# Front, full steps and last steps of a fused four-layer kernel put in another order

### What does this kernel compute?

```python
# 0: conditional bottleneck, weights made per sequence from cond
w_down = down_project * (cond @ down_gamma) + cond @ down_beta
w_up = up_project * (cond @ up_gamma) + cond @ up_beta
x = x + (relu(x @ w_down) @ w_up + x)
# 1: low-rank weight per sequence
U = (cond @ W_dec + b_dec).reshape(B, 257, 30)
x = x + x @ (U[:, :-1] @ V) + U[:, -1] @ V
# 2: attention over the 16 heads of each token, q = k = v
kx = modulated_linear(x, cond)              # style, product, demodulation
A = softmax(kx_h @ kx_j.T / 4)              # 16 x 16 for each token
x = x + modulated_linear(A @ kx, cond)
# 3: six branches joined, then an MLP with LayerNorm
h = ln(ln(x) * pw_g[ids] + pw_b[ids]) * cp_g[c] + cp_b[c]
t, s = ln(x) * tm_g[c] + tm_b[c], ln(x) * ms_g[m] + ms_b[m]
mem, noi, res = x + net(cond), x + net(c64), x + net(fs)   # three small networks
x = x + ln(silu(concat(w * (h, t, mem, noi, res, s)) @ W1 + b1) @ W2 + b2)
```

### What was edited?

Chunk 1's keys get a tile of their own (`kx_1`, which is `hnT`). In `fill`, TensorE does the first key projection ahead of chunk 1's up product, turns chunk 2 before chunk 1's key projection, and does chunk 2's up product at the end of `fill`; the hidden layer of the small networks comes later and their output moves into step 0. GpSimd makes all eight demodulations before the networks' part. In the first steps half of the value blocks go from ScalarE to VectorE, and key blocks are split differently between steps. In the full steps the u sums stand ahead of the transposes of x2T, and ScalarE makes four key blocks before it copies `gtm`. In the last steps, the whole attention of chunk 7 up to its last transposes comes ahead of the MLP (`hidden(4)`) of chunk 6, products and outputs of chunk 6 are ordered differently, and the last `hid_last` is made in two halves. The core of the diff:

```diff
@@ -152,14 +152,15 @@
         sq = x1r[:, :, :].rearrange("p l (k o) -> p l k o", k=2)
         rows = flat(pwgb[0:B, :, :])[:, 0:6 * D].rearrange("p (r j) -> p r j", r=6)
         rows2 = h1[0:B, :, :]
-        mx = es_f32[:, 0:384].rearrange("p (m a b) -> p m a b", m=3, a=2)
-        mth = es_f32[:, 384:768].rearrange("p (m a b) -> p m a b", m=3, a=2)
+        mx = flat(x2k[:, :, :])[:, 0:384].rearrange("p (m a b) -> p m a b", m=3, a=2)
+        mth = flat(x2k[:, :, :])[:, 384:768].rearrange("p (m a b) -> p m a b", m=3, a=2)
         mvec = xn[0:B, 0:3, :]
         mvT = flat(x2T[:, :, :])[:, 0:384].rearrange("p (m a b) -> p m a b", m=3, a=2)
         tsrc = xn[:, 3, :]
-        tparts = flat(x2k[:, 0:2, :]).bitcast(BF16)[:, 0:3 * D].rearrange("p (s j) -> p s j", s=3)
+        tparts = flat(gtm[:, :, :]).bitcast(BF16)[:, 0:3 * D].rearrange("p (s j) -> p s j", s=3)
         b1_row = h1[B:2 * B, 3, :]
         xT_1 = attnT
+        kx_1 = hnT
         x0_1 = av[:, :, :].rearrange("p h s -> p (h s)").rearrange("p (a n) -> p a n", a=2)
 
...
@@ -346,9 +347,10 @@
                 after(sp, d_kt, p - 1, 16)
                 for f in range(2):
                     sp.dma_start(k_dram[:, 8 * f:8 * f + 8].rearrange("b d h s -> (d h) b s"),
-                                 kx[:, f, :].rearrange("p (b s) -> p b s", s=S)).then_inc(d_kw, 16)
+                                 (kx_1 if p == 1 else kx)[:, f, :].rearrange("p (b s) -> p b s", s=S)).then_inc(d_kw, 16)
                 after(sp, d_vt, p - 1, 16)
-                sp.dma_start(v_dram.rearrange("(f d) h b s -> (d h) f (b s)", f=2), kx[:, :, :]).then_inc(d_vw, 16)
+                sp.dma_start(v_dram.rearrange("(f d) h b s -> (d h) f (b s)", f=2), (kx_1 if p == 1 else kx)[:, :, :]
+                             ).then_inc(d_vw, 16)
 
             def load_keys(p):
...
@@ -515,9 +519,8 @@
                                      ).then_inc(gs_dem, 1)
 
             gp.wait_ge(vs_ss, 1)
-            demodulation(0, 4)
+            demodulation(0, NC)
             networks()
-            demodulation(4, NC)
 
...
@@ -742,11 +746,11 @@
             def networks_hidden():
 
                 pe.wait_ge(s_late, LATE)
-                pe.wait_ge(vs_u, 4)
+                after(pe, v_kx, 0)
                 for m, (name, s) in enumerate(zip(MLPS, (condT, c64T, fsT))):
                     for a in range(2):
                         q = 64 * (2 * m + a)
-                        ins = mm(pk[:, q:q + 64], mw1[name][:, 128 * a:128 * a + 128], s, start=True, stop=True)
...
@@ -914,28 +918,36 @@
                 after(pe, a_act0, 1)
                 u_sums(0, x0)
                 v_sums(0)
+                pe.wait_ge(vs_ss, 1)
+                for z in range(3):
+                    mm(ph[:, 0:512], ident[:, :], flat(kwT[:, :, :]), start=True, stop=True)
+                after(pe, v_ys, 0)
+                proj(ph, kwT, ys, p_kx)
                 after(pe, v_x1, 0)
                 up(1)
-                after(pe, v_ys, 0)
-                pe.wait_ge(vs_ss, 1)
-                proj(ph, kwT, ys, p_kx)
                 u_sums(1, x0_1)
                 v_sums(1)
-                networks_hidden()
+                after(pe, d_x, 2, 16)
                 after(pe, v_x1, 1)
+                turn(P01, xin, p_xT)
                 after(pe, v_ys, 1)
                 proj(P23, kwT, xT_1, p_kx)
-                networks_out()
-                after(pe, d_x, 2, 16)
-                after(pe, v_kx, 1)
-                turn(P23, xin, p_xT)
                 after(pe, a_xT, 2)
                 down(2, xT)
+                networks_hidden()
+                after(pe, v_kx, 1)
+                up(2)
 
             def step(n, a, p, v, d, e):
                 if d is not None:
                     after(pe, v_p1, d)
                     quarter_turns(1, p_eT1)
+                if e is not None and first(e):
+                    pe.wait_ge(s_gain, 2 * 16)
+                    after(pe, g_oh, e)
+                    after(pe, v_kx, a - 1)
+                    gain(P23, D, p_tg)
...
@@ -986,6 +998,9 @@
                     after(pe, a_bk0, v, 8)
                     after(pe, a_av0, v - 1)
                     scores(0, p_s0)
+                if a == 2:
+                    after(pe, v_x0, 2, 2)
+                    u_sums(2, x0)
                 if e is not None:
                     after(pe, v_hid, e)
                     outputs(0)
@@ -995,30 +1010,40 @@
                     after(pe, v_sub0, min(d + 1, NC - 1))
                     after(pe, a_av1, d)
                     gain(pk, D, p_tg)
-                if a is not None:
+                if a is not None and a > 2:
                     after(pe, a_hnT, a - 4)
                     up(a)
+                if first(v):
+                    after(pe, a_bk1, v, 8)
+                    scores(1, p_s1)
+                    v_sums(2)
+                    networks_out()
+                if d is not None and first(d):
+                    pe.wait_ge(vs_row, 1)
+                    after(pe, g_ao, d)
+                    proj(ph, owT, attnT, p_o)
                 if v is not None:
                     after(pe, v_p0, v)
                     if v > 1:
                         after(pe, a_gtm, v - 1)
                     quarter_turns(0, p_eT0)
-                if d is not None:
-                    if first(d):
-                        pe.wait_ge(vs_row, 1)
+                if first(v):
+                    after(pe, v_ys, 2)
+                    proj(P23, kwT, ys, p_kx)
+                if d is not None and not first(d):
                     after(pe, g_ao, d)
-                    after(pe, v_yn, d - 1, 4)
-                    proj(ph, owT, attnT, p_o)
-                if v is not None:
+                    if a is None:
+                        proj(P01, owT, attnT, p_o)
+                    else:
+                        after(pe, v_yn, d - 1, 4)
+                        proj(ph, owT, attnT, p_o)
+                if v is not None and not first(v):
                     after(pe, a_bk1, v, 8)
                     scores(1, p_s1)
+                if a is not None and a > 2:
+                    u_sums(a, x0)
                 if d is not None:
                     after(pe, v_x0, min(d + 3, NC - 1), 2)
-                    if first(d):
-                        pe.wait_ge(s_gain, 2 * 16)
-                        after(pe, g_oh, d)
-                        gain(P23, D, p_tg)
-                        after(pe, a_gtm, d)
                     after(pe, v_x2, d, 2)
                     after(pe, a_hnT, d - 1)
                     for j in range(NT):
@@ -1026,21 +1051,20 @@
                             q = D * j + 128 * f
                             ins = tr(P23[:, q:q + 128], x2T[:, f, 128 * j:128 * j + 128], ident[:, :])
                     ins.then_inc(p_x2k, 1)
-                if a is not None:
-                    u_sums(a, x0)
                 if v is not None:
                     after(pe, a_et0, v)
                     after(pe, a_bv0, v, 8)
                     values(0, p_av0)
-                if a is not None:
+                if a is not None and a > 2:
...
@@ -1101,20 +1127,18 @@
                 after(pe, a_et0, v)
                 after(pe, a_bv0, v, 8)
                 values(0, p_av0)
-                after(pe, v_p1, v)
-                quarter_turns(1, p_eT1)
-                after(pe, a_osb0, v)
-                quarter_turns(0, p_back0)
-                after(pe, v_yn, d - 1, 4)
-                hidden(4, x2T, p_hx, start=True)
                 after(pe, a_et1, v)
                 after(pe, a_bv1, v, 8)
                 values(1, p_av1)
+                after(pe, a_osb0, v)
+                quarter_turns(0, p_back0)
+                after(pe, a_osb1, v)
+                quarter_turns(1, p_back1)
+                after(pe, v_yn, d - 1, 4)
+                hidden(4, x2T, p_hx, start=True)
                 after(pe, v_xn, d, 4)
                 after(pe, a_gtm, d)
                 turn(P01, xn, p_xnT)
-                after(pe, a_osb1, v)
-                quarter_turns(1, p_back1)
 
             def step_d7(d, e):
...
@@ -1128,16 +1152,17 @@
                 after(pe, v_tT, e)
                 hidden(2, tT, p_ht)
                 after(pe, v_sT, e)
+                hidden(10, xnT, p_hs)
                 after(pe, v_hn, e, 4)
                 turn(P23, h1_6, p_hnT)
                 after(pe, a_av0, d)
                 after(pe, a_av1, d)
                 after(pe, g_ao, d)
                 proj(pk, owT, attnT, p_o)
-                hidden(10, xnT, p_hs)
                 after(pe, v_hT, e)
                 after(pe, g_oh, d)
                 gain(P01, D, p_tg)
+                hidden(0, hnT, p_hid, stop=True)
                 after(pe, a_hnT, e)
                 after(pe, v_x2, d, 2)
                 for j in range(NT):
@@ -1145,19 +1170,19 @@
                         q = D * j + 128 * f
```

(144 more changed lines are left out.)

67 lines of the change are left out of this document (44 added, 23 removed).

### What does the profiler show before the change?

How to read it: one execution, slowest core, us unless ns; L and a number is a source line. 1 busy time by engine, 2 the same in 40 slices (tenths; PEclk the granted TensorE clock), 3 DMA queues, 4 the chain that set the end, 5 groups by cost and what they waited for, 6 DMA issues and landing times.

```text
span 505.7 us, 10186 instructions
## 1 busy us (share of the span) xinstructions
PE 430.8 (85%) x4182; PEld 270.8 (54%) x4182; DVE 336.5 (67%) x635; ACT 276.1 (55%) x414; POOL 172.2 (34%) x146
## 2 busy tenths in 40 slices
PE   6995846768489998999999899999997799869994
PEld 4795514636355566556655565565554446524442
DVE  1456454675948778877886887488747577773747
ACT  1110125594479549846984798479739746612110
POOL 3003940069802413243223414232413243234242
PEclk9998777689679999999999999999999899998989
DMA  7649399544883637571967093524546041143001
GB/s 244 250 119 234 115 253 318 144 128 100 246 218 95 168 125 190 169 220 55 230 186 210 26 273 91 163 70 145 135 117 171 2 121 46 49 125 83 1 22 62
DMA packets 74438, 72.31 MB, mean 143 GB/s; under 512 B 54803, under 2 KB 57943, under 8 KB 74007
## 3 DMA queue, kind: packets, MB, share of 16 engines
q1 hardware_dynamic: 69815, 54.07, 38.6%
q0 software_dynamic: 3424, 11.54, 8.1%
q10 hardware_dynamic: 1152, 6.05, 3.7%
HBM read 50.37 MB, written 21.27 MB: 142 GB/s over the span
## 4 chain that ended last, share of the span: by engine, by line
PE 55%; DVE 18%; ACT 12%; issue 7%; DMA 4%; POOL 3%; SPq 1%; ACTq 0%; DVEq 0%; POOLq 0%
PE ph L823 15%; PE pk L802 6%; PE ph L785 5%; ACT bd L1232 4%; PE ph L832 4%; PE pp L841 3%; PE pk L823 2%; PE pp L785 2%; DMA v_dram<-kx 2%; ACT bd L1219 2%; DMA up_gb<-up_dram 2%; DVE kx L1648 1%; PE pk L793 1%; PE pk L723 1%; DVE hid L1719 1%
## 5 line engine op out<-in xcount | busy, mean ns | idle before, releaser
L1232 ACT ACTIVATE bd<-vc,ownrow 128x512 f32<-128x512 f32 x124 | 78.4, 713 | 0.0
L1219 ACT ACTIVATE bd<-kc,ownrow 128x512 f32<-128x512 f32 x110 | 70.1, 711 | 0.3
L514 POOL TENSOR_TENSOR demod<-demod,neghalf 128x32 f32<-128x32 f32 x8 | 45.2, 5676 | 41.4 <-DVE demod L1521 41.4
L802 PE MATMUL pk<-bd,kc 128*32 128x128 f32 x1024 | 34.1, 291 | 2.9 <-DVE bd L1607 2.9
L802 PEld LDWEIGHTS pk<-bd,kc 128*32 128x32 f32 x1024 | 29.5, 117 | 12.8 <-issue 9.4
L802 PE MATMUL pk<-bd,et 128*32 128x128 f32 x1024 | 32.5, 281 | 1.6 <-ACT bd L1232 1.6
L802 PEld LDWEIGHTS pk<-bd,et 128*32 128x32 f32 x1024 | 28.3, 113 | 6.1 <-issue 4.5
L793 PE MATMUL pk<-ident,osb 128*128 128x128 f32 x128 | 21.0, 288 | 9.0 <-DVE osb L1597 6.7
L785 PE MATMUL ph<-attnT,owT 128*128 128x512 f32 x48 | 24.4, 655 | 4.6 <-DVE h L1736 4.6
L832 PE MATMUL ph<-w,hid 128*128 128x256 f32 x112 | 27.9, 392 | 0.0
L823 PE MATMUL ph<-x2T,w 128*128 128x512 f32 x56 | 25.9, 605 | 1.2 <-DVE h L1854 1.2
(11 more groups left out here) (331 smaller groups left out, 904.6 us busy)
## 6 DMA issues: line engine op xcount, KB each, us to landing
up_gb<-up_dram SPq DMA_DIRECT2D x10, 512.0 KB, 8.6
xin<-in_x SPq DMA_DIRECT2D x8, 512.0 KB, 6.8
k_dram<-kx SPq DMA_DIRECT2D x16, 256.0 KB, 3.5
v_dram<-kx SPq DMA_DIRECT2D x8, 512.0 KB, 5.9
kt<-k_dram SPq DMA_DIRECT2D x8, 512.0 KB, 6.3
vt<-v_dram SPq DMA_DIRECT2D x8, 512.0 KB, 5.1
x1r<-x_dram SPq DMA_DIRECT2D x8, 512.0 KB, 7.1
av_dram<-av SPq DMA_DIRECT2D x8, 512.0 KB, 4.0
```

The costliest lines, as they stand in the source:

```text
L514: gp.tensor_tensor(q, q, neghalf[:, 0:4 * CB].rearrange("p (l a b) -> p l a b", l=2, a=2), ALU.pow).then_inc(gs_dem, 1)
L802: ins = mm(pk[32 * r:32 * r + 32, o:o + 128], weights(h, 4 * i + r)[:, 16 * pair:16 * pair + 32], bd[:, h, 8 * i + 2 * r + pair, :], start ...
L1219: fn(bd[:, h, :, 16 * b:16 * b + 16].rearrange("p (q z) x -> p q z x", z=2), kc[:, 16 * h:16 * h + 16, :].rearrange("p q (z x) -> p q z x" ...
L1232: fn(bd[:, h, :, 16 * b:16 * b + 16], vc[:, SH * h:SH * h + SH, :], ACT.Copy, scale=ownrow[:, 1, b:b + 1]).then_inc(s, 1)
```

### How fast was the old version?

| what | value |
|---|---|
| median of 3 runs (lowest, highest) | 509.19 us (507.98, 509.21) |
| the profiled execution, its span | 507.55 us, 505.7 us |
| PE (TensorE matmul) busy | 430.8 us, 85% |
| DVE (VectorE) busy | 336.5 us, 67% |
| ACT (ScalarE) busy | 276.1 us, 55% |
| POOL (GpSimd) busy | 172.2 us, 34% |
| DMA | 72.31 MB, mean 143 GB/s |
| chain that ended last, by engine | PE 55%, DVE 18%, ACT 12%, issue 7%, DMA 4%, POOL 3% |

### What was predicted before the run?

The prediction took TensorE to bound the kernel, with idle time mostly waiting in a poor order. Its terms summed as 509.2 - 13 (front and first two steps) - 3 (full steps) - 6 (last stretch) = 487 us, range 476 to 500.

### Faster or slower?

The edit saved 6.0% of the run time.

The changed kernel took 478.95 us (median of 4, 476.2 to 481.77) against 509.2 us before, a ratio of 0.9401 (95% interval 0.9335 to 0.9466). The profiled execution of the first measurement took 479.26 us (span 477.5), that of the second has a span of 469.3 us.

What follows compares the result with a forecast made beforehand.

Steps and rivals of the forecast that it cites:

- The step that named the second key tile: Front: a second key tile removes VectorE's wait for the 8.34 us store of chunk 0's keys; part of 13 us.
- The front's 13 us: Front and first two steps: a bit under half of TensorE's 30.6 us idle time comes back, 13 us.
- The full steps' 3 us: Full steps: u sums moved ahead of the transposes fill a 0.93 us hole; five such steps give some 3 us.
- The last steps' 6 us: Last stretch: 3.72 us wait hidden under a product, chunk 6's second output and statistics off the final chain; about 6 us.
- The rival: Steps 0 and 1: VectorE becomes the bound, 10 us more there, only 8 us gained elsewhere, 511 us; chance of slower 0.08.

### Why was the prediction right in direction and wrong in its parts?

The forecast was 487 us (476 to 500), from 13 us in the front, 3 in the full steps and 6 in the last steps; measured were 478.95 and, a second time, 472.97 us. The direction held; the first time lies in the range, the second 3 us under it, and the gain was 30 to 38 us instead of 22. Each of the two measurements has a trace, called the first and the second here. That the first time fell into the range is in part luck: by the trace the front gave 12 us more than forecast, and the full steps, which lost time, took 9 us of that away again.

**The main cause of the gain** is that one-time work and the next chunks' weights no longer stand ahead of attention work in the engines' fixed orders, from the fill to step 1. The place where chunk 0's last layer begins came 24.7 us earlier (30.4 in the second trace; there 6.8 us were gained up to chunk 0's key product, 10.3 from it to chunk 0's first scores, 5.2 from these to chunk 1's first scores, and 8.1 from these to the last layer). It takes both halves. In the fill, moving only the small networks behind the first key blocks brought the kernel before from 510.1 to 504.12 us; the earlier key product on top gave 501.3 us, though it brought the first scores 12.5 us forward. In steps 0 and 1, the first two behind the fill, the changed kernel was set back in two ways. With VectorE's old order (weight sums, up and down weights ahead of chunk 1's softmax) and one load at its old place in SyncE's queue it took 484.43 us, and chunk 1's first scores lay 21.6 us ahead of its second ones instead of 9.3 (13.7 in the first trace). With eight value blocks and the early key blocks on ScalarE again it took 482.29 us, and step 0, from chunk 0's first scores to chunk 1's, took 41.0 us instead of 34.3 (35.5). In the first of these two the load, held up by VectorE's weights, kept back a reload that TensorE waited for, 5.58 us, so VectorE's share of it is not shown alone.

**The step that named the second key tile failed.** The prediction read the chain through the 8.34 us store of chunk 0's keys, behind which chunk 1's keys were written to the same tile, and took this wait for the cause. The tile alone gave 3 us (507.18 against 510.1), and the changed kernel with the tile shared again took 470.96 us, no more than with its own. The store was on the chain, but two gates stood close behind it: chunk 1's key product ended only 1.8 us before the store, and chunk 0's keys, which landed at 72.8 us, were turned only at 82.5 us, since ScalarE's way through the networks and a copy came first. In the new order the store is over when the load of the values goes out (61.9 us), and chunk 1's key product is ready at 62.3 us, so the wait is empty.

**The front's 13 us were mis-sized**: 24.7 to 30.4 us. The step took a bit under half of TensorE's 30.6 us of idle time from 55 to 161.7 us and counted nothing for the clock. The idle time came out as sized: in the same stretches of the first trace it fell by 14.0 us. What was missing is 5.8 us of shorter busy time in them, and 6.7 us ahead of them, where TensorE had waited 4.01 us for sums that stood on VectorE behind chunk 1's up weights (now 0.41 us) and had chunk 1's up product ahead of the key product. In the three stretches the time at the lower level of the clock, twice (1 - granted clock) times the length, was 11.6 + 13.8 + 13.9 = 39 us and became 3.3 + 10.3 + 6.8 = 20 us in the first trace. Product groups show the price: chunk 0's attention output product took 6.04 us before, 6.03 in the first trace of the changed kernel, where it had waited 3.15 us for its reloaded input, and 3.67 in the second, where it had waited 1.34. Filling a hole paid twice, and opening one cost twice: in the kernel with VectorE's old order the same product waited 5.58 us and then took 6.20. One hole is filled with work of no other use: ahead of chunk 0's key product the change puts six matmuls (2.84 us) whose result is written over, and the key product took 3.69 us at a granted clock of 1.00, against 5.42 at 0.68 before. The prediction did not count them, and no run takes them out alone.

**The full steps' 3 us were sized from a hole that gave only part of it, and did not arrive.** The step moved the sums of u ahead of the transposes of x2T and counted five holes of 0.93 us. The hole fell to 0.48 us in four steps; in the fifth, which has no next chunk and so no such sums, it stayed. With the instruction stream shifted, by 32 one-column matmuls near its start, the five steps took 230.8 us against 234.0 before: 1.7 of these 3.2 us lie in the four steps, 1.5 in the fifth, where a 1.46 us wait for VectorE ahead of the attention's output product went, which the prediction had not named. That these come to the 3 us of the forecast is luck. In the changed kernel as it is the steps took 239.6 us (237.2 the second time): two holes of 2.92 and 2.32 us in the middle of product groups, and a stretch of lower clock after the first. They went when the instruction stream was shifted, and each ended 2.3 to 2.6 us after a transfer of the instruction queue, so by these runs TensorE waited for its instructions there. No wait of the profile before foretold them.

**The last steps' 6 us were a little high where they were counted, and the gain lies in part elsewhere.** The last stretch, for which they were forecast, took 57.7 us instead of 62.5, 4.8 us less. The 3.72 us wait for the normalised rows fell to 0.41 us as forecast, and one new wait of 1.84 us, for the last hidden tile, was not foreseen. From the start of chunk 5's last layer to the end the gain is 9.0 us; the rest of it lies in the step with chunk 7's attention, which the prediction did not count: a wait of 2.28 us for ScalarE went there, and with it the slow clock of the products behind it (3.28 us for a group that now takes 1.95). With the old last steps put back the 3.72 us and the 2.28 us wait returned, and the kernel lost some 6.5 us by ratio against the second measurement (0.9406 against 0.9278, with intervals that touch) and nothing against the first, so the whole time says no more than that.

**The rival did not come about.** It had VectorE become the bound of steps 0 and 1 through the value blocks. The opposite was measured: without them on VectorE step 0 took 6.6 us longer than in the second trace of the changed kernel, since ScalarE's queue, not VectorE's busy time, was what TensorE waited for (7.73 us for one copy).

### What carries over to other kernels?

A wait on the chain is worth its length less the next wait behind it: ask what each engine would wait for next if the wait were gone; here the product itself ended 1.8 us before the store, and ScalarE turned the keys 9.7 us after they had landed. In this pipelined kernel one-time set-up work paid for standing behind the first softmax and the first copies in every engine's list, the queue of loads and stores included, and an earlier start was worth little until each step that follows was cleared as well. When a change is sized, begin at the first hole of the stretch, give a filled hole its length and the clock that comes back after it, and look through the new trace for holes within groups of products.

### What did the runs show of the hardware that was not expected?

TensorE stopped in the middle of a group of products at the same two instructions in all six traces with the changed order and the unshifted instruction stream (2.92 and 2.32 us in the first trace, 2.95 and 1.08 us in the second), and went on 2.3 to 2.6 us after a 16 KB transfer of the instruction queue each time; 32 small products added near the start of the kernel removed both holes. Around the holes the DMA engines were nearly full: in the first trace the profile's busy share was 0.90 from 176.5 to 179.5 us and 1.02 from 229 to 232.5 us, against 0.52 over the full steps. That the transfers came late behind this traffic would fit; it was not tried.

The same 32 products, one column wide, at the start of the kernel left TensorE at a granted clock of 0.51, its lower level, from 23 to 71 us although it was busy for 47.79 of those 48.20 us, and the kernel ended 15 to 21 us later than the two measurements without them.
